# New order of work in the first pair of batches of a fused two-layer kernel

## The diff under test

SP loads the ids first, and W's first two chunks earlier. DVE instead of POOL adds the diagonal, ahead of the bounds. The first layer of batch 1 and the splits of A21, S3, A22 and S1, which stood ahead of the scale of W, now stand behind M1 and between the pieces of W; T2 and T4 are made behind the first four pieces, T3 ahead of piece 16. In the later pairs DVE's `split_s4` and `split_s2` stand earlier, and `join_x` behind `tick(p, 5)`.

```diff
-            load_x(0)
             sp.dma_start(ids[:, 0, :], cond.rearrange("(a b) -> a b", a=1).to_broadcast([P, B])).then_inc(ids_in, 16)
             sp.dma_start(ids[:, 1, :], lang.rearrange("(a b) -> a b", a=1).to_broadcast([P, B])).then_inc(ids_in, 16)
+            load_x(0)
             load_x(1)
+            load_chunk(0)
             sp.wait_ge(ids_in, 32)
             load_matrix(0)
             load_matrix(1)
+            load_chunk(1)
             sp.dma_start(a_words.rearrange("p (k n) -> p k n", n=ER), aT.rearrange("(k p) n -> p k n", p=P)
                          ).then_inc(a_in, 16)
             sp.dma_start(wr_words.rearrange("p (k n) -> p k n", n=E), wrT.rearrange("(k p) n -> p k n", p=P)
                          ).then_inc(wr_in, 16)
-            for i in range(4):
-                load_chunk(i)
+            load_chunk(2)
+            load_chunk(3)
             sp.dma_start(b_words, bT).then_inc(b_in, 16)
             for i in range(4, 8):
                 load_chunk(i)
-            for b in (2, 3):
-                load_x(b)
-                load_matrix(b)
+            load_x(2)
+            load_matrix(2)
             spill(0, A11)
             spill(0, A12)
+            load_x(3)
+            load_matrix(3)
             for j in (S3, A22, S1):
...
-            pool.wait_ge(consts_made, 3)
-
-            def add_diagonal(i):
-                j, half = CHUNKS[i]
-                pool.wait_ge(w_in[i], 16)
-                for g in range(4):
-                    spot = words(j)[:, g, g * P:(g + 1) * P]
-                    ins = nc.gpsimd.tensor_tensor(spot, spot, ident[:], ALU.add)
-                ins.then_inc(diagonal_in, 1)
-
-            pool.wait_ge(bound_in, 1)
-            add_diagonal(0)
-            pool.wait_ge(bound_in, 5)
-            add_diagonal(4)
...
             layer0(0)
             turn_w(0, 2)
             spread_w(0)
-            layer0(1)
-            route(0)
             turn_w(1, 2)
             spread_w(1)
+            route(0)
             turn_w(2, 2)
             spread_w(2)
 
             for p in range(NP - 1):
+                product(0, p, M1)
                 if p == 0:
-                    product(0, p, M1, {0: lambda: turn_x(2, 0, 3), 4: lambda: spread_x(2)})
-                else:
-                    product(0, p, M1)
+                    turn_x(2, 0, 3)
+                    layer0(1)
+                    spread_x(2)
...
+                if b > 1:
+                    act.wait_ge(x_low_in, 4 * b)
                 if b > 0:
-                    act.wait_ge(x_low_in, 4 * b)
                     act.wait_ge(x_top_in, b)
+                if b == 1:
+                    act.wait_ge(x_sums_in, 5)
                 for i in range(4):
-                    idle = x_ring[:, (4 * b + i // 2) % UNITS, :].bitcast(BF16)[:, (i % 2) * NQ:(i % 2 + 1) * NQ]
+                    idle = unused[:, i * NQ:(i + 1) * NQ] if b < 2 else x_ring[:, (4 * b + i // 2) % UNITS, :].bitcast(BF16)[:, (i % 2) * NQ:(i % 2 + 1) * NQ]
...
+                if i == 0:
+                    act.wait_ge(x_sums_in, 10)
+                if i % 4 == 0:
+                    act.wait_ge(diagonal_in, i // 4 + 1)
...
                     if n == 0:
                         act.wait_ge(w_scale_in, 3)
                         act.wait_ge(b_low_in, 3)
+                        act.wait_ge(t_made, 1)
+                    if n == 4:
+                        act.wait_ge(t_made, 3)
+                    if n == 16:
                         act.wait_ge(t_made, 4)
...
             bound_x(0)
+            bound_x(1)
             split_x(0)
-            bound_x(1)
             split_x(1)
+            bound(0)
+            bound(1)
             split_a1(0)
-            bound(0)
...
-            bound(1)
-            split_a2(0)
-            split_s3(0)
             bound(2)
-            split_a22(0)
-            split_s1(0)
             bound(3)
             act.wait_ge(w_scale_in, 2)
...
             for i in range(4, 8):
                 bound(i)
+            pieces(0, 4)
+            exponentials(0)
             bound_x(2)
-            pieces(0, 2)
-            exponentials(0)
-            pieces(2, 2)
+            pieces(4, 2)
+            split_a2(0)
+            split_s3(0)
+            pieces(6, 2)
+            split_a22(0)
+            split_s1(0)
+            snap1(0, 0)
+            split_gated(0)
             split_x(2)
+            pieces(8, 2)
             bound_x(3)
+            pieces(10, 2)
+            exponentials(1)
+            split_s2(0)
+            split_s4(0)
             for p in range(NP - 1):
-                if p == 0:
-                    pieces(4, 4)
-                snap1(0, p)
-                split_gated(2 * p)
-                tick(p, 0)
-                split_s4(p)
-                split_s2(p)
-                exponentials(2 * p + 1)
-                tick(p, 1)
-                if p == 0:
-                    pieces(8, 4)
+                if p > 0:
+                    snap1(0, p)
+                    split_gated(2 * p)
+                    tick(p, 0)
+                    split_s4(p)
+                    split_s2(p)
+                    exponentials(2 * p + 1)
+                    tick(p, 1)
...
+            def add_diagonal(i):
+                j, half = CHUNKS[i]
+                dve.wait_ge(w_in[i], 16)
+                for g in range(4):
+                    spot = words(j)[:, g, g * P:(g + 1) * P]
+                    ins = nc.vector.tensor_tensor(spot, spot, ident[:], ALU.add)
+                ins.then_inc(diagonal_in, 1)
...
             split_x(0)
+            add_diagonal(0)
             top_x(1)
...
             split_x(1)
-            split_a1(0)
             dve.wait_ge(ids_in, 32)
...
-            split_a2(0)
-            split_s(0)
-            dve.wait_ge(bound_in, 4)
             dve.wait_ge(diagonal_in, 1)
             for i in range(4):
                 dve.wait_ge(w_in[i], 16)
...
+            split_a1(0)
             join_w(1, BT, 1)
             take_w(1, BT, 1)
             invert(BT, 1, TOP / 32)
+            add_diagonal(4)
+            dve.wait_ge(ra_high_in, 1)
...
-            for i in range(4, 6):
-                dve.wait_ge(w_in[i], 16)
-            dve.wait_ge(diagonal_in, 2)
-            dve.wait_ge(t_made, 1)
-            nc.vector.tensor_tensor(words(T2), words(B22), words(T1), ALU.subtract).then_inc(t_made, 1)
...
-            nc.vector.tensor_tensor(words(T3), words(B22), words(T3), ALU.subtract).then_inc(t_made, 1)
...
-            nc.vector.tensor_tensor(words(T4), words(B21), words(T2), ALU.subtract).then_inc(t_made, 1)
             dve.wait_ge(bound_in, 8)
...
             find_back(0)
+            pieces(0, 4)
+            gates(0)
+            dve.wait_ge(t_made, 1)
+            dve.wait_ge(bound_in, 6)
+            nc.vector.tensor_tensor(words(T2), words(B22), words(T1), ALU.subtract).then_inc(t_made, 1)
+            dve.wait_ge(t_made, 2)
+            dve.wait_ge(ra_low_in, 2)
+            dve.wait_ge(bound_in, 8)
+            nc.vector.tensor_tensor(words(T4), words(B21), words(T2), ALU.subtract).then_inc(t_made, 1)
             top_x(2)
             join_x(2)
-            pieces(0, 2)
-            gates(0)
+            pieces(4, 2)
             scale_x(2)
-            pieces(2, 2)
+            split_a2(0)
+            pieces(6, 2)
+            split_s(0)
+            split_s1(0)
+            split_gated(0)
             split_x(2)
+            pieces(8, 2)
+            top_x(3)
+            join_x(3)
+            pieces(10, 2)
+            scale_x(3)
+            gates(1)
+            split_s2(0)
+            split_s4(0)
             for p in range(NP - 1):
                 if p == PIECE_PAIR:
                     make_next(0)
-                if p == 0:
-                    pieces(4, 4)
-                split_s1(p)
-                top_x(2 * p + 3)
-                split_gated(2 * p)
-                join_x(2 * p + 3)
-                tick(p, 0)
-                scale_x(2 * p + 3)
-                split_s4(p)
-                gates(2 * p + 1)
-                split_s2(p)
-                tick(p, 1)
-                if p == 0:
-                    pieces(8, 4)
+                if p > 0:
+                    split_s1(p)
+                    top_x(2 * p + 3)
+                    split_gated(2 * p)
+                    split_s4(p)
+                    join_x(2 * p + 3)
+                    tick(p, 0)
+                    scale_x(2 * p + 3)
+                    split_s2(p)
+                    gates(2 * p + 1)
+                    tick(p, 1)
...
                 if p == 0:
+                    dve.wait_ge(bound_in, 4)
+                    nc.vector.tensor_tensor(words(T3), words(B22), words(T3), ALU.subtract).then_inc(t_made, 1)
                     pieces(16, 4)
...
                 if p + 2 < NP:
                     top_x(2 * p + 4)
+                tick(p, 5)
+                if p + 2 < NP:
                     join_x(2 * p + 4)
```

(22 more changed lines are left out.)

## What the kernel has to compute

```python
x = x + einsum('bct,bcd->bdt', x, weights[cond])
logits = einsum('btd,ed->bte', x, Wr) + one_hot(lang) * 5.0
topw, topi = top_k(logits, 2)
gates = sum(one_hot(topi) * softmax(topw)[..., None], axis=-2)
h = einsum('btd,erd->bter', x, A)
x = x + einsum('btd,od->bto', x, W) + 2.0 * einsum('bter,bte,eor->bto', h, gates, B)
```

## Where the time went without the edit

| what | value |
|---|---|
| time, median of 3 runs (lowest, highest) | 1627.88 us (1624.23, 1632.26) |
| the profiled execution: its time, its span | 1629.56 us, 1627.8 us |
| PE, PEld busy | 1479.6 us (91%), 761.5 us (47%) |
| DVE, ACT, POOL busy | 698.6, 569.0, 109.0 us |
| PE busy from 40 to 50 us, 70 to 80 us, 140 to 150 us | 4.99, 0.00, 9.71 us |
| granted PE clock from 70 to 80 us, 200 to 220 us | 0.50, 1.00 |

### Its profile

The page is one execution under the profiler, slowest core; times in us unless marked ns, Lnnn a source line. Parts: engine busy times, 40 slices in busy tenths (PEclk is TensorE's granted clock), DMA queues, the critical chain, the costliest instruction groups (busy, mean ns, idle before and its releaser), DMA issues.

```text
span 1627.8 us, 22878 instructions
## 1 busy us (share of the span) xinstructions
PE 1479.6 (91%) x8968; PEld 761.5 (47%) x8968; DVE 698.6 (43%) x1577; ACT 569.0 (35%) x1029; POOL 109.0 (7%) x168
## 2 busy tenths in 40 slices
PE   2156899898999999998999999999999999999999
PEld 2123455454555555554555554444444444444444
DVE  4777664775777677667766741000000000000000
ACT  5546575454656465545455520000000000000000
POOL 0000000011111111111111000000000000000000
PEclk9667999999999999999999999999999999999999
DMA  8302366344545554454445349343343344344331
GB/s 296 126 26 77 145 226 213 132 164 155 180 158 177 173 180 160 156 179 173 138 158 191 119 136 327 120 132 120 120 131 121 120 127 132 120 126 133 120 123 50
DMA packets 91706, 242.51 MB, mean 149 GB/s; under 512 B 12496, under 2 KB 20432, under 8 KB 91344
## 3 DMA queue, kind: packets, MB, share of 16 engines
q1 hardware_dynamic: 81488, 209.58, 37.9%
q0 software_dynamic: 10112, 31.47, 6.2%
HBM read 135.76 MB, written 105.25 MB: 148 GB/s over the span
## 4 chain that ended last, share of the span: by engine, by line
PE 53%; DVE 3%; DMA 2%; issue 1%; ACT 0%; POOL 0%; SPq 0%; ACTq 0%; DVEq 0%
PE bank_x L573 17%; PE bank_z L573 13%; PE raw L573 10%; PE bank_y L573 6%; PE ps_ra L509 2%; PE bank_x L527 1%; PE raw L491 1%; DMA wall<-wT 1%; PE bank_z L527 1%; DMA out<-out_sb 1%; PE bank_y L527 1%; PE raw L527 1%; DVE comb L1091 0%; DVE comb L1087 0%; DVE x_ring L1015 0%
## 5 line engine op out<-in xcount | busy, mean ns | idle before, releaser
L573 PE MATMUL bank_x<-wall,comb 128*128 128x512 f16 x2304 | 528.4, 386 | 11.5 <-ACT out_sb L802 7.6
L573 PE MATMUL bank_z<-wall,comb 128*128 128x512 f16 x1536 | 348.7, 384 | 11.1 <-DVE wall L1152 11.1
L573 PEld LDWEIGHTS bank_x<-wall,comb 128*128 128x128 f16 x2304 | 226.0, 99 | 283.7 <-issue 25.5
L573 PEld LDWEIGHTS bank_z<-wall,comb 128*128 128x128 f16 x1536 | 151.7, 99 | 194.4 <-issue 20.0
L1138 DVE SCALAR_TENSOR_TENSOR out_sb<-bank_z,back,out_sb 128x512 f32<-128x512 f32 x32 | 24.0, 748 | 437.6 <-PE bank_z L527 437.6
L573 PE MATMUL bank_y<-wall,comb 128*128 128x512 f16 x768 | 177.1, 385 | 0.0
L573 PE MATMUL raw<-wall,comb 128*128 128x512 f16 x768 | 171.0, 379 | 3.1 <-ACT out_sb L797 3.1
L491 PE MATMUL raw<-wc_parts,x_ring 128*128 128x128 f16 x1536 | 100.0, 226 | 32.5 <-ACT full L722 30.3
L697 ACT ACTIVATE x_ring<-x_ring,x_scale 128x512 f16<-128x512 f32 x128 | 88.4, 714 | 101.1 <-DVE x_ring L1015 96.0
L573 PEld LDWEIGHTS raw<-wall,comb 128*128 128x128 f16 x768 | 75.1, 98 | 94.0 <-issue 3.6
L573 PEld LDWEIGHTS bank_y<-wall,comb 128*128 128x128 f16 x768 | 73.4, 99 | 86.8 <-issue 3.3
(11 more groups left out here) (156 smaller groups left out, 1222.4 us busy)
## 6 DMA issues: line engine op xcount, KB each, us to landing
x_spill<-comb SPq DMA_DIRECT2D x105, 512.0 KB, 3.0
comb<-x_spill SPq DMA_DIRECT2D x105, 512.0 KB, 3.4
x_ring<-x SPq DMA_DIRECT2D x64, 512.0 KB, 5.8
out<-out_sb SPq DMA_DIRECT2D x111, 256.0 KB, 4.2
w_spill<-wall POOLq DMA_DIRECT2D x112, 128.0 KB, 2.5
wall<-w_spill SPq DMA_DIRECT2D x7, 2048.0 KB, 11.6
wall<-wT SPq DMA_DIRECT2D x8, 1024.0 KB, 13.2
wall<-wT POOLq DMA_DIRECT2D x8, 1024.0 KB, 6.2
```

Source lines behind the costliest of these rows:

```text
L573: mm = nc.tensor.matmul(into[:], left, tile[:, right * NQ:(right + 1) * NQ], start=(opens and k == 0 and part + right == 0), stop=(k == KH ...
```

## Timing with the edit

The kernel now needs 1.5% less time.

The changed kernel took 1602.04 us (median of 4 runs, 1599.33 to 1602.87) against 1626.06 us before (4 runs, 1622.80 to 1632.26): a ratio of 0.9845, with a 95% interval of 0.9812 to 0.9878.

The account below looks back on a forecast made before the run. The prediction held that the DVE and POOL chain held W's scale in the first pair, and that DVE paces the pieces. From 1627.9 us it took 13 and 6 us off, giving 1609 us, range 1595 to 1621.

Parts of the forecast that it names:

- an earlier end of the first pair: First pair: of some 30 us, 8 left if DVE never rests behind M1, more as moved work fills waits; 13 us taken.
- The mechanism named for it: Later pairs: `split_s4` fills a wait for PE, shortening the DVE chain ahead of ACT's evacuation by about 1.2 us a subtraction.
- the term for the later pairs: First layer's fourth group waits for ACT's evacuation, 19.6 us in 12 waits; over some ten pairs, allowing for misses, 6 us.
- the lead: First pair: 28 us moved out of the scale's way; M1 begins near 60 us, bounded by loads and ACT's eight bounds.
- The work that came back: First pair, DVE between the pieces of W: 13.3 us of subtractions and 8.9 us of splits return, 22 us.
- the filling: First pair: moved work fills DVE's waits for PE and ACT, so more than 8 us is left; 13 us taken.
- The other side: M1 only near 75 us, all 22 us count, later order gives nothing: 1635 us; slower by over 0.5% had chance 0.05.

## Review

### Why the time fell as forecast, and why the parts did not

The forecast was 1609 us, 13 us from an earlier end of the first pair and 6 us from the later pairs; the time was 1602.04. The direction and the range held, but both terms were mis-sized, in opposite directions: measured alone, the first pair gave 7.0 us and the later pairs 21.5. That the sum came within 7 us of the time is in part luck, as the two misses offset each other.

**The main cause is the order in the later pairs.** With that order alone the kernel before took 1606.8 instead of 1628.3 us; with the new first pair alone it took 1621.3. In 14 later pairs the fourth group of the first layer's matmuls waited, mostly 1.34 us, for an accumulator that ACT evacuates late. Such waits came to 22.3 us up to 1000 us, and to 3.3 us after the change.

**The mechanism named for it was right, its size was not.** The prediction said that DVE's `split_s4`, moved into a wait for PE, shortens the chain behind which ACT evacuates by about 1.2 us. With this move alone the wait fell from 1.34 to 0.20 us in quiet pairs and the time to 1609.0 us, 19.3 us less. One reading was off: the prediction let the chain end with `split_s2` and a tick, but ACT's evacuation began at 483.94 us, right behind `split_s2`, while DVE's tick ran from 483.78 to 484.26. The failed step is the term for the later pairs: it took ten pairs at 1.2 us, "allowing for misses", as 6 us, half of its own product, with no row behind the halving. There were 14 such waits, and the later order alone brought 21.5 us.

**PE's clock was a second part, and not all of it was the order's.** In two pairs of the profiled run PE also kept its clock behind a shorter wait. In one, the wait for ACT's snapshot of M6 was 3.83 us before, the granted clock from 387.4 to 390.0 us was then 0.50, the level of 1.2 GHz, and the pair took 59.50 us; after the change that wait was 2.90 us, the clock of the pair 1.00, the level of 2.4 GHz, and the pair 54.38 us. The Trainium skill says in "TensorE: Matmul & The Clock Gate" (What's actually happening) that PE's clock has these two levels, by how busy it has been; this trace agrees, with 0.50 in the stretch behind that wait. But in this pair the order did not settle it: with the same later order, and W's first chunk loaded behind the matrices, the wait was 3.31 us, the clock fell, and the pair took 57.52 us; with `split_s2` alone moved, a wait of 3.38 us was followed by a clock of 1.00. So some 3 us of this pair's gain belong to the execution that was profiled. In the other pair the wait fell from 2.05 to 0.26 us, and with the new later order it took 51.68 us at a clock of 1.00 in each profile.

**A second chain was not seen.** `split_s2` ahead of gates, DVE's routing arithmetic, takes 2.6 us out of one path, yet alone it brought only 11.3 us (1617.1 us): gates then ends 1.1 us later, ACT's exponentials wait for it, and ACT evacuates behind them. The gain of the change is large because the first move shortens both paths to the evacuation.

**The first pair: the lead was smaller than taken.** M1 was expected near 60 us, some 30 us earlier; it began at 66.33, 23.6 us earlier. The prediction took the loads and the bounds as the limit. But the scale hangs on a chain that starts with the first layer's matrix, and this was used at 14.62 us instead of 11.13, since it now lies behind 1 MB of W, and x behind the ids. With that chunk behind the matrix the matrix was used at 12.26 and the first piece of W started at 61.36 instead of 63.72 us; the remaining 1.1 us go with the later arrival of x, which was not tried by itself. The next rows of the changed kernel show further waits (timeline; PE, then DVE and ACT):

```profile
35.85 1.44 PE L481 MATMUL raw<-wc_parts,x_ring 128*128 128x128 f16 x12 [7.43 <-ACT full L719]
...
37.54 0.29 DVE L1039 TENSOR_REDUCE w_most<-ps_g 128x1 f32<-128x128 f32 x1 [5.61 <-PE ps_g L602]
...
50.71 1.95 ACT L871 ACTIVATE b_parts<-wall,w_scale 128x512 f16<-128x512 f32 x3 [4.99 <-DVE w_scale L1051]
```

ACT takes two bounds ahead of the evacuation, so PE waits 7.43 us instead of 3.36, DVE 5.61 us behind PE, and ACT itself 4.99 us behind DVE. The last four bounds of W follow there on ACT and end at 60.66 us; PE turned the bound at 61.09, and M1 began 5.2 us behind that. This stretch, for which a start near 60 us left no room, was there before as well, with 6.1 us (83.77 to 89.89).

**The work that came back was sized right, the filling a little too high.** 22 us were to return on DVE behind the scale. The rows give 13.3 us of subtractions and 8.0 us of splits, 21.3. The first piece of W started 22.8 us earlier (63.72 instead of 86.50), the last product 5.2 us earlier, so 17.6 us were given back and about 4 us hidden; 5 had been taken, on the larger lead. With T3 made in one block only, its subtraction cut from 4.42 to 0.28 us, the last product started at 170.22 us instead of 175.34; 1.5 us of this lead was there ahead of the subtraction, 3.6 us came with it. The fall from 13 to 5 or 7 us is thus the lead's, 22.8 instead of 30. Where PE paid is plain in the changed kernel:

```profile
81.37 0.37 PE L587 MATMUL ps_g<-ident,x_top 128*1 128x128 f32 x1 [7.84 <-DVE x_top L974]
...
98.13 2.88 PE L499 MATMUL ps_ra<-ra_parts,comb 128*128 128x136 f16 x24 [7.35 <-DVE comb L1087]
...
109.21 0.37 PE L587 MATMUL ps_g<-ident,x_top 128*1 128x128 f32 x1 [8.20 <-DVE x_top L974]
```

PE finished M1 early and then waited behind T2 and T4, behind the split of A22 and behind batch 3's bound: 23.4 us in three waits, where the kernel before had waits of 1.89 and 8.97 us between the start of M1 and M2. So M2 began at 109.71 instead of 112.89 us, and only 3.2 us of the lead were left there. At the first, the first layer of batch 1 stood ready behind the waiting instruction; that its place in PE's queue cost anything was not tried.

**The other side did not come.** It needed M1 near 75 us and nothing from the later pairs; the 22 us did nearly all count, but the lead was larger.

What stays open: how much of the 7 us that the timed runs give for the first pair had arisen by its end (with its old order the last product began at 180.49 to 181.36 us in four profiles, with the new one at 174.03 and 175.34, so 5.2 to 7.3 us earlier), and what the placing of `tick(p, 5)` is worth by itself.

### What to carry to other kernels

In a repeated stage, price a small wait by the number of its repeats before looking at a large one that occurs once: here waits of mostly 1.34 us in 14 places were worth three times a start moved by 23 us. When an engine waits for another that works in order, list every chain that ends at that instruction; here an operation moved into idle time shortened both, while two operations exchanged shortened one and lengthened the other. And work moved behind a gate is only saved where the engine that paces the stretch would have rested.

### What the runs showed of the hardware

With two loads of ids, 16 KB each, issued ahead of x, the DMA engines moved 5 to 11 GB/s from 1.6 to 4.8 us, where the kernel before, with x first, moved 273 on average, and about 400 GB/s from 6 us on, and ACT had x at 9.08 us instead of 5.89, though x was issued only 0.9 us later (at 1.7 instead of 0.8 us).

The gap between waiting and time was larger than the waits alone: in a quiet pair removing a wait of 1.34 us took 1.50 us off the pair (52.75 to 51.25), and a pair whose wait fell from 2.05 to 0.26 us lost 3.45 us (55.13 to 51.68), its clock going from 0.97 to 1.00. The length of a wait did not settle by itself whether the granted clock fell: behind waits of 2.05 us (before) and 3.17 us (after) it was 0.58 and 0.54 in the next 2 to 3 us, and behind one of 3.38 us (with `split_s2` alone moved) it was 1.00 in the next 3.5 us.
